# Attention and the expert loop in one engine block

**Trace summary.** The page is one execution under the profiler, slowest core; times in us unless marked ns, Lnnn a source line. Parts: engine busy times, 40 slices in busy tenths (PEclk is TensorE's granted clock), DMA queues, the critical chain, the costliest instruction groups (busy, mean ns, idle before and its releaser), DMA issues. The chain is left out here.

```text
span 964.4 us, 27595 instructions
## 1 busy us (share of the span) xinstructions
PE 907.3 (94%) x8840; PEld 544.9 (57%) x8841; DVE 770.7 (80%) x1794; ACT 556.9 (58%) x928; POOL 523.9 (54%) x576
## 2 busy tenths in 40 slices
PE   5999999999899999989999999998897999999995
PEld 3457656566565655656565565665653555555552
DVE  8998889989698988969899898887885555555553
ACT  4686867768486686847768677684842111111110
POOL 2426464664546465454554645546452777777774
PEclk8998999999899999989999999999797999999998
DMA  9323142443414344242433524316544555555550
GB/s 314 103 61 101 51 144 62 138 103 99 146 46 136 88 121 130 68 137 58 136 93 105 142 72 115 96 35 194 212 162 117 167 175 170 164 168 168 173 171 18
DMA packets 81960, 119.52 MB, mean 124 GB/s; under 512 B 20465, under 2 KB 45797, under 8 KB 81839
## 3 DMA queue, kind: packets, MB, share of 16 engines
q1 hardware_dynamic: 69359, 83.74, 32.2%
q0 software_dynamic: 11408, 34.17, 9.4%
q10 hardware_dynamic: 1072, 0.02, 0.1%
HBM read 55.24 MB, written 38.13 MB: 97 GB/s over the span
## 5 line engine op out<-in xcount | busy, mean ns | idle before, releaser
L540 POOL TENSOR_TENSOR p_lo<-pf,p_hi 77x512 f16<-77x512 f32 x128 | 147.1, 1154 | 213.4 <-ACT p_hi L1166 213.1
L1165 ACT ACTIVATE pf<-scoresT,exp_scale 77x512 f32<-77x512 f32 x256 | 174.5, 682 | 74.9 <-PE scoresT L892 60.4
L1664 PE MATMUL mo<-e_w,x2T_hi 128*128 x576 | 184.1, 381 | 0.7 <-DVE x2T_lo L1701 0.7
L1166 ACT ACTIVATE p_hi<-scoresT,exp_scale 77x512 f16<-77x512 f32 x256 | 174.8, 683 | 0.0
L1684 ACT ACTIVATE x2T_hi<-mt 128x512 f16<-128x512 f32 x72 | 43.0, 597 | 179.7 <-PE mt L1653 179.7
L1711 DVE SCALAR_TENSOR_TENSOR res<-mo,inv,row 128x512 f32<-128x512 f32 x72 | 54.1, 751 | 90.7 <-PE mo L1664 90.7
L1253 DVE TENSOR_REDUCE negmax<-work 128x4 f32<-128x308 f32 x256 | 112.6, 468 | 0.3 <-PE work L944 0.3
L1664 PE MATMUL mo<-e_w,x2T_lo 128*128 x288 | 109.8, 381 | 0.0
L1635 POOL DMA_INDIRECT out<-res,row x72 | 71.5, 993 | 64.8 <-DVE xn L1696 56.5
L540 DVE TENSOR_TENSOR p_lo<-pf,p_hi 77x512 f16<-77x512 f32 x128 | 98.4, 784 | 9.4 <-ACT p_hi L1166 7.7
L864 PE MATMUL work<-wo_hi,cT_hi 128*128 128x512 f16 x256 | 97.4, 381 | 0.3 <-DVE cT_lo L1231 0.2
(11 more groups left out here) (262 smaller groups left out, 2171.6 us busy)
## 6 DMA issues: line engine op xcount, KB each, us to landing
row<-rows_by_expert SPq DMA_DIRECT2D x72, 257.5 KB
q_st<-q_hi SPq DMA_DIRECT2D x256, 64.0 KB, 2.0
xt<-in_x SPq DMA_DIRECT2D x15, 1024.0 KB, 8.8
q_st<-q_lo SPq DMA_DIRECT2D x128, 64.0 KB, 2.0
ebuf<-in_L_ffn_expert_w SPq DMA_DIRECT2D x14, 512.0 KB, 7.7
er<-in_L_ffn_expert_w SPq DMA_DIRECT2D x7, 1024.0 KB, 14.7
rows_by_expert<-zrow SPq DMA_DIRECT2D x8, 257.5 KB
out<-res,row POOLq DMA_INDIRECT x72, 2.7
```

Source lines behind the costliest of these rows:

```text
L540: return tt.tensor_tensor(pp[1][0:LK, g % 2, j, :], pf[:, j, :], pp[0][0:LK, g % 2, j, :], ALU.subtract)
L1165: nc.scalar.activation(pf[:, j, :], sbank[n % SB][0:LK, :], ACT.Exp, scale=exp_scale[0:LK, :])
L1166: nc.scalar.activation(pp[0][0:LK, g % 2, j, :], sbank[n % SB][0:LK, :], ACT.Exp, scale=exp_scale[0:LK, :]).then_inc(sem("exp_done"), 1)
L1664: ins = nc.tensor.matmul(obank2[u % 2][:, :], x2T[ia][:, u % 2, k, :], w, start=k == 0 and n == 0, stop=k == KT - 1 and n == 2)
```

**Timings so far.**

| what | value |
|---|---|
| time, median of 3 runs | 963.38 us (960.46 to 965.33) |
| profiled execution, time | 966.26 us |
| profiled execution, span in the trace | 964.4 us, 27595 instructions |
| TensorE matmul busy | 907.3 us (94%) |
| VectorE busy | 770.7 us (80%) |
| ScalarE busy | 556.9 us (58%) |
| GpSimd busy | 523.9 us (54%) |
| mean granted TensorE clock | 0.97 of full speed |

**Task.**

```python
x = x + cross_attention(layernorm(x), ctx, ctx)       # x (4, 2048, 512), ctx (4, 77, 256), 16 heads
x2 = layernorm(x)                                     # then the expert part
chosen = argmax(x2 @ gate_w.T, axis=-1)               # gate_w (8, 512)
x = x + x2 + x2 @ expert_w[chosen].T                  # expert_w (8, 512, 512), one expert for each row
```

**Modification.** The second block is dissolved. Its five engine programs become functions (`experts_sync`, `experts_gpsimd`, `experts_tensor`, `experts_scalar`, `experts_vector`), each called as the last line of that engine's program in the first block. `tbank` and `obank2` are now other names for the PSUM banks `sbank` and `obank` of the attention. The programs are otherwise the same line for line, but TensorE has one more wait between the transposes of its first tile and its first product.

```diff
+        tbank, obank2 = sbank, obank
...
+        def experts_sync(sp):
+            for u in range(NAHEAD, U):
+                load_rows(sp, first_row(sp, u), u)
...
+        def experts_tensor(pe):
...
+            tr(0, 0)
+            pe.wait_ge(sem("work_used"), use(Chunk(B - 1, CPB), "E", E - 1, KT - 1) + 1)
+            tiles(pe, body)
...
+        def experts_vector(dve):
...
+            norm(0, 1, 0)
+            norm(1, 1, 1)
+            lo(0, 0)
+            tiles(dve, body)
...
             for u in range(NAHEAD):
                 load_rows(sp, firsts[u], u)
+            experts_sync(sp)
...
+            experts_gpsimd(pool)
...
             iterations(pe, iteration)
+            experts_tensor(pe)
...
             iterations(act, iteration)
+            experts_scalar(act)
...
             iterations(dve, iteration)
-    U = UNROLL
-    with ExitStack() as st:
...
-        tbank = [st.enter_context(nc.psum_tensor(f"mt{i}", [P, 512], F32)) for i in range(2)]
-        obank2 = [st.enter_context(nc.psum_tensor(f"mo{i}", [P, 512], F32)) for i in range(2)]
-        blk = st.enter_context(nc.Block())
...
+            experts_vector(dve)
```

More of the change, by code:

```diff
@@ L540, in p_lo, with tiles @@
             return tt.tensor_tensor(pp[1][0:LK, g % 2, j, :], pf[:, j, :], pp[0][0:LK, g % 2, j, :], ALU.subtract)
+        U = UNROLL
+        xn2 = at("xn2", [P, U, DM], F32, "q_st", 16384)
+        x2T = [at(f"x2T_{s}", [P, 2, KT, P], F16, "pf", n * 2048) for n, s in enumerate(("hi", "lo"))]
+        res = at("res", [P, U, DM], F32, "pp")
+        tbank, obank2 = sbank, obank
+        assert NTILE % U == 0
+        def tiles(eng, body):
+            with eng.Fori(0, NTILE // U - 1) as k:
+                for u in range(U):
+                    body(k * U + u, k, u)
+            for u in range(U):
+                body(NTILE - U + u, NTILE // U - 1, u)
@@ new lines, in has, with experts_gpsimd, add, body @@
+        def has(t):
+            return not isinstance(t, int) or t < NTILE
+        def experts_sync(sp):
+            for u in range(NAHEAD, U):
+                load_rows(sp, first_row(sp, u), u)
+            with sp.Fori(1, NTILE // U) as k:
+                for u in range(U):
+                    sp.wait_ge(sem(f"out{u}"), 16 * k)
+                    load_rows(sp, first_row(sp, k * U + u), u)
+        def experts_gpsimd(pool):
+            def add(t, u):
+                wait_alone(pool, "xn2_ready", t + 1)
+                nc.gpsimd.tensor_tensor(row[:, u, 0:DM], row[:, u, 0:DM], xn2[:, u, :], ALU.add)\
+                    .then_inc(sem("sum_ready"), 1)
+            def body(t, k, u):
+                if has(t + 1):
+                    add(t + 1, (u + 1) % U)
+                wait_alone(pool, "res_ready", t + 1 + 2)
+                nc.gpsimd.indirect_dma_start(
+                    out=out_rows, out_offset=bass.IndirectOffsetOnAxis(ap=row[:, u, C_ID:C_ID + 1].bitcast(I32), axis=0),
+                    in_=res[:, u, :], in_offset=None, bounds_check=NTOK - 1, oob_is_err=False)\
+                    .then_inc(sem(f"out{u}"), 16)
+            add(0, 0)
+            tiles(pool, body)
+            for u in range(U):
+                wait_alone(pool, f"out{u}", 16 * (NTILE // U))
@@ new lines, in experts_tensor, with tr, mm, body @@
+        def experts_tensor(pe):
+            HL = ((0, 0), (1, 0), (0, 1))
+            def tr(t, u):
+                pe.wait_ge(sem("xn2_ready"), t + 1)
+                pe.wait_ge(sem("t_used"), t + 1)
+                for k in range(KT):
+                    ins = nc.tensor.transpose(tbank[u % 2][:, k * P:(k + 1) * P], xn2[:, u, k * P:(k + 1) * P],
+                                              ident[:])
+                ins.then_inc(sem("t_filled"), 1)
+            def mm(t, u):
+                e = pe.value_load(tab[0:1, 1, bass.ds(t, 1)], min_val=0, max_val=E - 1)
+                pe.wait_ge(sem("t_used"), t + 1 + 2)
+                pe.wait_ge(sem("res_ready"), t + 1)
+                for k in range(KT):
+                    for n, (ia, ib) in enumerate(HL):
+                        w = e_w[:, bass.ds(e, 1), ib, k, :].rearrange("p a n -> p (a n)")
+                        ins = nc.tensor.matmul(obank2[u % 2][:, :], x2T[ia][:, u % 2, k, :], w,
+                                               start=k == 0 and n == 0, stop=k == KT - 1 and n == 2)
+                ins.then_inc(sem("o_filled"), 1)
+            def body(t, k, u):
+                if has(t + 1):
+                    tr(t + 1, (u + 1) % U)
+                mm(t, u)
+            tr(0, 0)
+            pe.wait_ge(sem("work_used"), use(Chunk(B - 1, CPB), "E", E - 1, KT - 1) + 1)
+            tiles(pe, body)
@@ new lines, in experts_scalar, with body, norm, lo @@
+        def experts_scalar(act):
+            act.nop().then_inc(sem("o_filled"), 2)
+            def body(t, k, u):
+                act.wait_ge(sem("t_filled"), t + 1)
+                act.wait_ge(sem("o_filled"), t + 1)
+                nc.scalar.activation(x2T[0][:, u % 2, :, :], tbank[u % 2][:, :].rearrange("p (k n) -> p k n", k=KT),
+                                     ACT.Copy).then_inc(sem("t_hi"), 1)
+            tiles(act, body)
+        def experts_vector(dve):
+            dve.nop().then_inc(sem("t_used"), 2)
+            dve.nop().then_inc(sem("res_ready"), 2)
+            def norm(t, loads, u):
+                dve.wait_ge(sem(f"row_in{u}"), 16 * loads)
+                nc.vector.tensor_scalar(xn2[:, u, :], row[:, u, 0:DM], row[:, u, C_RSTD:C_RSTD + 1],
+                                        row[:, u, C_NMR:C_NMR + 1], ALU.mult, ALU.add).then_inc(sem("xn2_ready"), 1)
+            def lo(t, u):
+                dve.wait_ge(sem("t_hi"), t + 1)
+                nc.vector.tensor_tensor(x2T[1][:, u % 2, :, :], tbank[u % 2][:, :].rearrange("p (k n) -> p k n", k=KT),
+                                        x2T[0][:, u % 2, :, :], ALU.subtract).then_inc(sem("t_used"), 1)
+            def body(t, k, u):
+                if has(t + 2):
+                    norm(t + 2, k + (u + 2) // U + 1, (u + 2) % U)
+                if has(t + 1):
+                    lo(t + 1, (u + 1) % U)
+                dve.wait_ge(sem("o_filled"), t + 1 + 2)
+                dve.wait_ge(sem("sum_ready"), t + 1)
+                nc.vector.scalar_tensor_tensor(out=res[:, u, :], in0=obank2[u % 2][:, :], scalar=inv[:, S_E:S_E + 1],
+                                               in1=row[:, u, 0:DM], op0=ALU.mult, op1=ALU.add)\
+                    .then_inc(sem("res_ready"), 1)
+            norm(0, 1, 0)
+            norm(1, 1, 1)
+            lo(0, 0)
+            tiles(dve, body)
@@ L1589, in _ @@
             iterations(dve, iteration)
-    U = UNROLL
-    with ExitStack() as st:
-        xn2 = at("xn2", [P, U, DM], F32, "q_st", 16384)
-        x2T = [at(f"x2T_{s}", [P, 2, KT, P], F16, "pf", n * 2048) for n, s in enumerate(("hi", "lo"))]
-        res = at("res", [P, U, DM], F32, "pp")
-        tbank = [st.enter_context(nc.psum_tensor(f"mt{i}", [P, 512], F32)) for i in range(2)]
-        obank2 = [st.enter_context(nc.psum_tensor(f"mo{i}", [P, 512], F32)) for i in range(2)]
-        blk = st.enter_context(nc.Block())
[L1598 to L1718, removed]
```

**Outcome.** Run time stayed within half a per cent, down by 0.3%.

The changed kernel takes 959.46 us (median of 11 runs, 955.64 to 962.01) against 961.99 us for the kernel before, measured beside it (11 runs, 960.46 to 965.33). The ratio is 0.997 with a 95% interval of 0.9955 to 0.9984: the change saves 0.3%, 1.5 to 4.3 us.

The account below looks back on a forecast made before the run. TensorE was taken to set the pace on either side of the seam, where only the engines' meeting held work. 963.4 - 3.8, and a little for the chance of the better clock, gave 959.2 us, within 955.5 and 963.0.

Parts of the forecast that it names:

- What bounds the seam: Seam near 728 us: neither data nor buffers hold VectorE's first normalisation; it should begin at about 728.5 instead of 732.27 us.
- What holds VectorE for 3.89 us at the border: After VectorE's last expert split at 728.38 us: only the meeting of the engines, put down to TensorE's queue, holds it.
- The term of 3.8 us: At the seam: the first normalisation and everything behind it move forward, about 3.8 us off the path.
- The fallback for a slower outcome: At the seam: engines fetch expert code, waiting as long as for the meeting, and low clock lasts; about 965 us; slower 0.04.
- The clock: TensorE, still idle for 2.6 us at the seam (726.46 to about 729.1), was expected to keep its clock fall.
- If the low clock went: Behind the seam: about 2.3 us more would come back, 1.76 in the products and some 0.5 in the transposes.
- The other case: Low clock lasting until 738.8 us although work resumes earlier: about 1.9 us would be lost again.
- The earlier row loads: At the seam: later row loads are issued earlier too, which only helps; no size given.

**Why the total came close, and which step of the prediction failed.**

The main cause of the gain is one instruction. In the trace of the kernel before, every engine runs a drain instruction at the end of the block before it reports to the others. VectorE's and TensorE's drains end with their last work, but at this border GpSimd's drain took 6.52 us: it ended at 731.8 us, while VectorE, the last engine with work, had finished at 728.4 us. Merging the blocks takes this drain off the path. When the merged kernel was given a meeting of the five engines by semaphores at this place, and a drain of GpSimd ahead of it, VectorE idled 3.37 us and the time was that of the kernel before (ratio 0.9993, 0.9979 to 1.0008). With the same meeting and no drain it idled 0.23 us and the gain stayed (ratio 0.9968, 0.9952 to 0.9984; the merged kernel itself has 0.997).

Below, the seam is the stretch from the end of TensorE's last transposes of the expert matrices to the start of its transposes of the third row tile. It took 13.31 us before the change and 8.95 us after, 4.36 us less.

The forecast was 959.2 us, 4.2 us under the 963.4 us then known. Measured are 959.46 us and a saving of 2.5 us against the 961.99 us of the larger sample, with an interval of 1.5 to 4.3 us.

- **What bounds the seam.** The prediction said that neither data nor buffers hold VectorE's first normalisation, and that it would start right behind VectorE's last expert split, 3.8 us earlier. It held: measured from TensorE's last expert transposes, it starts at 1.84 us (721.13 - 719.29) in place of 5.81 (732.27 - 726.46), 3.97 us earlier.
- **What holds VectorE for 3.89 us at the border.** This step failed. The prediction said that only the meeting of the engines holds it, following the releaser that the trace names, TensorE's queue. A meeting by semaphores alone cost VectorE 0.23 us in the merged kernel, and a second border, with jumps and meeting, 0.57 us in the kernel before. What the engines met for was GpSimd's drain of 6.52 us. It was there to be read in the trace of before; TensorE had drained by 726.5 us, and its semaphore event was merely among the last of the meeting, at 732.0 us. The term of 3.8 us came out near all the same, because it was read off the idle time, and the merge takes away the drain together with the meeting.
- **The fallback for a slower outcome**, that each engine waits as long for the code of the expert loop, did not come: in the merged kernel VectorE goes into its first normalisation without idle time.
- **What was left out of the sum: part of the drain's time is paid later.** In each of the four merged kernels without a drain at the seam, GpSimd stalls once for 2.50 us, ahead of the same output scatter (the kernel's 113th indirect DMA), and TensorE ends its expert loop 0.5 us later: 215.1 us from the third tile's transposes to its last product, against 214.6 us in the kernel before and in the merged kernel with the drain put back. (The two-block kernels with a second border or an early drain need 215.1 and 215.0 us, as the low clock there lasts into the third tile's transposes.) The drain at the end of these four takes 6.355 us. In all four kernels with a drain of GpSimd at or just ahead of the seam no idle time that the trace puts down to GpSimd's issue is over 0.9 us in the loop, and the end drain takes 5.93 us. So 0.5 + 0.4 us of the gain are given back. Line 582 in the timeline of the merged kernel, and its last drain:

```profile
872.32 0.99 POOL L582 DMA_INDIRECT out<-res,row  x1 [0.73 <-issue]
873.34 1.11 POOL L574 TENSOR_TENSOR row<-row,xn 128x512 f32<-128x512 f32 x1
876.94 0.99 POOL L582 DMA_INDIRECT out<-res,row  x1 [2.50 <-issue]
```

```profile
L411 POOLq DRAIN  x1: 6355/6355/6355, 947.2 to 947.2; - x1
```

  and the last drain of the kernel before:

```profile
L1591 POOLq DRAIN  x1: 5927/5927/5927, 958.2 to 958.2; - x1
```

- **The clock.** The prediction kept the low clock, and it was right to: TensorE still idles 2.43 us and then 1.23 us, and runs at half clock through most of its first product group. The eight transposes ahead of it now run at full clock (1.11 us for 1.97), while the wait behind them grew (1.23 us for 0.74), and 0.39 us of the 4.36 come from there. If the low clock went, 2.3 us more were expected. When TensorE was given 14 further transposes to do in its idle time, it did go, and 1.66 us more came back (2.05 with the 0.39); this kernel had a ratio of 0.9941 to the kernel before. The other case, a low clock that lasts although work resumes earlier, was seen when the kernel before was given a further drain of GpSimd right behind its last scatter: VectorE's idle time at the border fell from 3.89 to 1.29 us, and the longer low clock took back about 0.9 of these 2.6 us.
- **The earlier row loads** were said only to help. With them held back in the merged kernel, VectorE's third normalisation waited 1.43 us, but TensorE did not wait for it, and the ratio was 0.9968, that of the merged kernel. The seam was 0.83 us longer, at the low clock; one trace can't tell whether the loads had to do with it.

So there is luck in how close the total came. In the traces a seam shorter by 4.36 us (3.97 for the earlier start, 0.39 from the clock) met 0.9 us that were given back and that no term of the sum held, and the base measured 1.4 us lower in the larger sample: a saving of 4.2 us was forecast, and 2.5 us were measured.

The Trainium skill, "VectorE: DVE Perf Modes", section "The DRAIN you can't avoid", describes the drains of a program's preamble and postamble as constant at about 12 ns on all five engines. The drains here end a block of the kernel's own and are another case. Where an empty block gave the engines nothing to wait for, four of them are of that size (7 to 19 ns) and GpSimd's took 40 ns; behind the attention they took 128 to 1203 ns, and GpSimd's 6518 ns. Whoever takes the 12 ns for every drain would price this border at nothing but the meeting.

**What to carry to other kernels.**

At a border between blocks, read the drain of each engine on the line that ends the block, and take the one that ends last, whatever engine the trace names as the releaser. In this kernel, where GpSimd had computed and issued 64 indirect DMAs, its drain took 6.5 us once it could start. Merging the blocks took it off the path (1.5 to 4.3 us of the whole), and so in part did a drain placed earlier, where GpSimd had time (0.5 to 3.0 us). And where TensorE must be idle for a few microseconds, harmless work in the gap can pay: 14 transposes into an unused bank delayed nothing here and shortened the seam by 1.66 us.

**What the runs showed of the hardware.**

- GpSimd's drain took 6518 ns, behind the same stretch of computing and indirect DMAs, in three kernels: two that end a block there and the merged one with a drain of its own. It took 40 to 47 ns where another drain had just gone before. Whether the indirect DMAs or GpSimd's other work make it long, no run tells. Called right behind the last scatter its record is 8624 ns, but that begins at 716.3 us, while the last scatter's issue ends at 718.44 us; from there it is 6.5 us again. It isn't the landing of the scatters that takes this long: in the kernel before, GpSimd had already waited for their semaphores before its drain began at 725.3 us.
- Without that drain GpSimd stalled once for 2.50 us, in four kernels of four, ahead of the 113th of its 136 indirect DMAs. What it does in that time, and in the drain, no run here shows. The Trainium skill, "GPSIMD Engine Reference", section "Instruction dispatch", has a cost of about 6 us for loading code at the first call of a freshly loaded GpSimd kernel. That is near the drain's size, but no run here tells whether it has to do with it, and a cost of a first call alone would not come twice, as the long drain does in the kernel before (6.52 us at the border, 5.93 us at the end).
- TensorE's granted clock fell to the lower level (1.2 of 2.4 GHz) 2.1 us into the idle time in the kernel before. In the merged kernel it fell only behind 2.43 us of idle time, 1.11 us of work and 1.0 us of the next gap, and it did not fall at all with the first gap filled for 1.7 us and 0.90 and 1.14 us of idle time left. The Trainium skill, "TensorE: Matmul & The Clock Gate", Part 1, "The HAM clock gate", tells that idle time lowers the clock and sustained work restores it; the traces agree. The return moved: from the restart to the full clock it took 5.5 us in the merged kernel, 6.0 us in the kernel before, 8.6 us with the early drain and 8.7 us with the second border. Between two merged kernels that restart alike (2.44 and 2.43 us), with later row loads as the only change, the seam differed by 0.83 us, and the clock with it.
